# The first graph network of a two-graph kernel as ten units with three weight buffers, with a new order on each engine

### What is the reference?

```python
def gat_layer(x, mask, W, a_src, a_dst, bias, concat):
    xl = (x @ W).reshape(B, N, H, F)
    asrc = einsum('bnhf,hf->bnh', xl, a_src)
    adst = einsum('bnhf,hf->bnh', xl, a_dst)
    e = leaky_relu(asrc[:, :, None, :] + adst[:, None, :, :], 0.2)
    e = where(mask[..., None], e, NEG_INF)
    attn = softmax(e, axis=1)
    return einsum('bsdh,bshf->bdhf', attn, xl)   # concat or mean over heads, + bias
h = elu(gat_layer(x, mask, W1, ...))             # 4 heads
h = gat_layer(h, mask, W2, ...)                  # 1 head
x = layernorm(x + h)
y = x
for l in range(3):                               # single-head attention + feed-forward
    attn = softmax(where(mask, leaky_relu(si[:, :, None] + sj[:, None, :] + attn_b[l]), -inf))
    h = layernorm(y + attn @ y) * g1[l] + beta1[l]
    y = layernorm(h + gelu(h @ W1[l] + b1[l]) @ W2[l] + b2[l]) * g2[l] + beta2[l]
out = layernorm(x + y)
```

### Which lines change?

The eight heads and the two second-layer attentions of the two graphs become ten units in one sequence (unit 6 is the second layer of graph 0, unit 9 that of graph 1), with three weight buffers used by turns. The four integer blocks of each graph's first mask land in the weight stage, before the weights. The first attention vectors are products of TensorE with a transposed copy of the weights, and the second layer's row of source terms is made from the columns of xl2 (four small products) rather than from hT and the weights (eight products per graph). VectorE copies the first turned block of a unit, ScalarE the other three. Graph 1 has its own place for xl. Weight splits are spread over other places, and the last unit stands between the third and the fourth chunk of feed-forward step 0. Every engine's list is written anew; x, xT and the first weights are laid out by partition on the host. The diff, cut:

```diff
+    UNIT_OF_HEAD = (0, 1, 2, 3, 4, 5, 7, 8)
+    UNIT_OF_TWO = (6, 9)
+    BUFFER = (0, 1, 2, 0, 1, 2, 0, 1, 2, 1)
+    BUFFER_BEFORE = (None, None, None, 0, 1, 2, 3, 4, 5, 7)
...
+        def weights(k):
+            return (wt_a, wt_bc[:, 1], wt_bc[:, 0])[BUFFER[k]]
+        def xl_block(b, j):
+            if b == 0:
+                return xl[:, j, :]
+            return (xl_more[:, 0, :], xl_more[:, 1, :], n1[:].rearrange("p i d -> p (i d)"), spare[1][:, 0:2 * D])[j]
...
-        def turned_two(j):
-            return (gat_ps_turn[:, 0], gat_ps_turn[:, 1], ps_two[:, 0], ps_two[:, 1])[j]
+        def row_of(k):
+            return ps_two[:, 0] if k == UNIT_OF_TWO[1] else ps_row[:, k % 2]
...
+            def load_adjT(m):
+                for i in range(NB):
+                    sp.dma_start(stage[:, NB * m + i, :].bitcast(I32), t["adjT"][m, i * P:(i + 1) * P, :])\
+                        .then_inc(s_wst[NB * m + i], 16)
...
+                    else:
+                        sp.wait_ge(s_mask, w // NB * (NB + 1) + w % NB + 1)
                     sp.dma_start(w_stage(w), t["ff_w"][w]).then_inc(s_wst[w % STAGES], 16)
...
-            sp.dma_start(wg1[:], t["gat_w1"].rearrange("(k p) n -> p k n", p=P)).then_inc(s_first_in, 16)
-            for j, name in enumerate(("att_src1", "att_dst1")):
-                broadcast(att1[:, j, :], t[name].rearrange("h f -> (h f)"), s_first_in)
+            sp.dma_start(w1_turned, t["gat_w1T"]).then_inc(s_first_in, 16)
+            sp.dma_start(att1[:], t["att1T"]).then_inc(s_first_in, 16)
             load_xT(0)
-            load_adj(0, range(0, 2))
-            sp.dma_start(bias1[:], t["gat_b1T"]).then_inc(s_const, 16)
+            load_adjT(0)
+            sp.dma_start(wg1[:], t["gat_w1"]).then_inc(s_wg1, 16)
+            sp.dma_start(bias1[:], t["gat_b1T"]).then_inc(s_bias1, 16)
+            load_adjT(1)
             sp.dma_start(wg2[:, :, 0:D], t["gat_w2"].rearrange("(k p) n -> p k n", p=P)).then_inc(s_const, 16)
...
                 broadcast(att2[:, j, :], t[name].rearrange("h f -> (h f)"), s_const)
...
-            load_adj(0, range(2, NB))
             for b in range(B):
-                sp.dma_start(x1[:, b], t["x"][b].rearrange("(i p) n -> p i n", p=P)).then_inc(s_x, 16)
-            load_adj(1, range(0, 2))
+                sp.dma_start(x1[:, b], t["x"][b]).then_inc(s_x, 16)
             load_weights(range(0, STAGES))
+            load_adj(2, range(0, 2))
...
                 broadcast(dst[:].rearrange("p l d -> p (l d)"), t[name].rearrange("l d -> (l d)"), q_const)
-            load_adj(1, range(2, NB))
-            load_adj(2, range(0, 2))
-            load_xT(1)
+            broadcast(b2_in, t["ff_b2"].rearrange("l d -> (l d)"), q_const)
             load_adj(2, range(2, NB))
-            load_adj(3, range(0, 2))
-            load_adj(3, range(2, NB))
-            load_weights(range(STAGES, EARLY))
             sp.wait_ge(s_xl_ps, NB * B)
             broadcast(att_w.rearrange("p l j d -> p (l j d)"), t["attn_w"][1:L].rearrange("l d -> (l d)"), q_const)
-            broadcast(b2_in, t["ff_b2"].rearrange("l d -> (l d)"), q_const)
-            load_weights(range(EARLY, PIECES))
+            load_adj(3, range(0, 2))
+            load_weights(range(STAGES, 12))
+            load_adj(3, range(2, NB))
+            load_weights(range(12, PIECES))
...
+            def keep_v1():
+                dve.wait_ge(s_v_ps, 1)
+                nc.vector.tensor_copy(v1[:].rearrange("p k (j h) -> p k j h", j=2),
+                                      ps_v.rearrange("p k h j -> p k j h")).then_inc(s_v, 1)
...
-                    dve.wait_ge(s_adj[i % 2], 16 * (NB // 2 * m + i // 2 + 1))
-                    nc.vector.tensor_scalar(mask(MASK_SET[m])[:, i, :], adj_in[:, i % 2, :], 0, MASKED,
+                    if m < B:
+                        dve.wait_ge(s_wst[NB * m + i], 16)
+                        source = stage[:, NB * m + i, :].bitcast(I32)
+                    else:
+                        dve.wait_ge(s_adj[i % 2], 16 * (NB // 2 * (m - B) + i // 2 + 1))
+                        source = adj_in[:, i % 2, :]
+                    nc.vector.tensor_scalar(mask(MASK_SET[m])[:, i, :], source, 0, MASKED,
...
+            def masked(k, blocks=range(NB)):
+                b = unit_graph(k)
+                if blocks[0] == 0:
+                    dve.wait_ge(s_row, k + 1)
+                    dve.wait_ge(s_mask, (NB + 1) * (b + 1))
+                    if BUFFER_BEFORE[k] is not None:
+                        dve.wait_ge(s_turn, NB * (BUFFER_BEFORE[k] + 1))
+                    dve.sem_inc(s_past, 1)
+                for i in blocks:
+                    nc.vector.tensor_tensor_reduce(out=weights(k)[:, i, :], in0=row_of(k), in1=mask(b)[:, i, :], scale=1.0,
+                                                   scalar=LOWEST, op0=ALU.add, op1=ALU.max,
+                                                   accum_out=gat_top[:, k % 3, i:i + 1]).then_inc(s_top, 1)
...
-            dve.wait_ge(s_first_in, 16 * 3)
-            dot_products([(v1[:, k, j * HEADS + h:j * HEADS + h + 1], wg1[:, k, h * FH:(h + 1) * FH],
-                           att1[:, j, h * FH:(h + 1) * FH])
-                          for j in range(2) for k in range(DB) for h in range(HEADS)], 0)
...
-            make_mask(0, range(0, 2))
+            keep_v1()
             keep_rows(0)
-            make_mask(0, range(2, NB))
+            make_mask(0, range(NB))
             clear_diagonal(0)
-            prepare_head(0, 0, False, first=True)
-            make_mask(1, range(0, 2))
-            prepare_head(0, 1, False)
-            invert_head(0, 0)
-            make_mask(1, range(2, NB))
+            masked(0)
+            keep_destination(0)
+            shifts(0)
+            masked(1)
+            shifts(1)
+            invert(0)
+            masked(2, range(0, 2))
+            keep_first_turned(0)
+            masked(2, range(2, NB))
+            shifts(2)
+            make_mask(1, range(NB))
             clear_diagonal(1)
-            invert_head(0, 1)
+            invert(1)
+            elu(0)
+            masked(3, range(0, 2))
+            keep_first_turned(1)
+            masked(3, range(2, NB))
+            shifts(3)
+            keep_rows(1)
             dve.wait_ge(s_const, 16 * N_CONST)
             layer_two_terms(0)
-            prepare_head(0, 2, False)
+            invert(2)
+            elu(1)
+            masked(4, range(0, 2))
+            dve.wait_ge(s_bent, NB * HEADS)
+            keep_destination(1)
+            keep_first_turned(2)
+            masked(4, range(2, NB))
+            shifts(4)
             layer_two_terms(1)
-            elu(0, 0)
-            invert_head(0, 2)
-            prepare_head(0, 3, False)
-            invert_head(0, 3)
-            keep_rows(1)
+            invert(3)
+            elu(2)
+            masked(5, range(0, 2))
+            keep_first_turned(3)
+            masked(5, range(2, NB))
+            shifts(5)
             make_mask(2, range(0, 2))
-            elu(0, 1)
-            prepare_head(1, 0, False)
+            invert(4)
+            elu(3)
+            keep_first_turned(4)
             make_mask(2, range(2, NB))
             clear_diagonal(2)
-            elu(0, 2)
-            elu(0, 3)
-            biased_two(0)
-            invert_head(1, 0)
-            prepare_head(1, 1, True)
-            shifts_two(0)
+            prepare_vectors()
+            invert(5)
+            elu(4)
+            keep_first_turned(5)
+            masked(6)
+            shifts(6)
+            masked(7)
+            shifts(7)
+            invert(6)
+            elu(5)
+            keep_first_turned(6)
+            masked(8)
+            shifts(8)
             make_mask(3, range(0, 2))
-            invert_head(1, 1)
-            prepare_head(1, 2, True)
-            make_mask(3, range(2, NB))
-            clear_diagonal(3)
-            elu(1, 0)
-            invert_head(1, 2)
-            prepare_head(1, 3, True)
+            invert(7)
+            keep_first_turned(7)
             norm(0)
-            invert_head(1, 3)
             norm_end(0)
-            elu(1, 1)
             gat_first_terms(0)
             dve.wait_ge(q_small, 16 * SMALL)
             first_own_terms(0)
-            elu(1, 2)
+            invert(8)
+            elu(6)
+            keep_first_turned(8)
             prepare(0)
-            elu(1, 3)
-            biased_two(1)
-            prepare_vectors()
-            shifts_two(1)
+            elu(7)
+            make_mask(3, range(2, NB))
+            clear_diagonal(3)
             attention_inverse(0)
             attention_residual(0, 0)
             attention_norm(0, 0)
             h_lo_part(0, 0)
             h_whole(0, 1)
             h_lo_part(0, 1)
+            masked(9)
+            shifts(9)
+            invert(9)
+            keep_first_turned(9)
             norm(1)
             norm_end(1)
...
+            def gat_keep_turned(k, j):
```

(240 more changed lines are left out.)

447 lines of the change are left out of this document (164 added, 283 removed).

### Where does the old version spend its time?

How to read it: one execution, slowest core, us unless ns; L and a number is a source line. 1 busy time by engine, 2 the same in 40 slices (tenths; PEclk the granted TensorE clock), 3 DMA queues, 4 the chain that set the end, 5 groups by cost and what they waited for, 6 DMA issues and landing times.

```text
span 426.3 us, 5286 instructions; the slowest of 8 cores (419.1 to 426.3 us)
## 1 busy us (share of the span) xinstructions
PE 339.0 (80%) x1744; PEld 258.4 (61%) x1744; DVE 261.8 (61%) x733; ACT 229.4 (54%) x438; POOL 196.9 (46%) x184
## 2 busy tenths in 40 slices
PE   0845468768889788879689889988989898899990
PEld 0213133425447346777579669877877887699880
DVE  0470443765036697377728965892799289758476
ACT  1146276525799656636481685179248806843800
POOL 1002202772042633005544774777378657743972
PEclk9985778978989898999899999999999999999995
DMA  7799700110450010000000200100010000000011
GB/s 153 176 298 169 178 26 2 49 49 0 131 204 1 7 44 0 1 2 0 0 2 0 52 0 2 32 20 1 2 49 2 0 2 0 0 2 3 0 51 49
DMA packets 11723, 18.71 MB, mean 44 GB/s; under 512 B 1712, under 2 KB 4656, under 8 KB 11696
## 3 DMA queue, kind: packets, MB, share of 16 engines
q1 hardware_dynamic: 11696, 18.38, 16.7%
HBM read 17.32 MB, written 1.05 MB: 43 GB/s over the span
## 4 chain that ended last, share of the span: by engine, by line
DVE 26%; issue 16%; PE 14%; POOL 14%; ACT 10%; POOLq 0%; DVEq 0%; ACTq 0%
POOL g_lo L442 6%; PE ps_c L1266 3%; DVE h_lo L798 2%; POOL x_state L456 2%; POOL rstd_q L447 2%; DVE elu_t L788 2%; POOL x_state L453 2%; DVE stats_q L751 2%; DVE ps_d L807 2%; ACT wt_a L1046 2%; PE ps_d L1289 2%; DVE scrap L666 2%; DVE scrap L702 2%; DVE mv_q L755 2%; DVE n L762 1%
## 5 line engine op out<-in xcount | busy, mean ns | idle before, releaser
L442 POOL TENSOR_TENSOR g_lo<-elu_t,g_hi 128x512 fp32r<-128x512 f32 x48 | 63.4, 1347 | 19.9 <-ACT elu_t L1077 19.6
L447 POOL TENSOR_TENSOR rstd_q<-var_q,half 128x2 f32<-128x2 f32 (+1 forms) x27 | 19.3, 715 | 80.2 <-DVE var_q L758 80.1
L1413 PE MATMUL ps_d<-w_hi,g_hi 128*128 128x256 f32 x192 | 49.3, 293 | 6.9 <-ACT g_hi L1077 6.9
L1319 PE MATMUL ps_c<-wtT,xl 128*128 128x512 f32 x64 | 40.2, 732 | 15.1 <-ACT wtT L1017 15.0
L1413 PE MATMUL ps_d<-w_lo,g_hi 128*128 128x256 f32 x192 | 47.7, 285 | 0.0
L1068 ACT CAST h_hi<-elu_t 128x256 fp32r<-128x256 f32 x24 | 9.7, 406 | 64.7 <-DVE elu_t L788 64.2
L1413 PEld LDWEIGHTS ps_d<-w_hi,g_hi 128*128 128x128 f32 x192 | 37.2, 194 | 8.1 <-ACT g_hi L1077 7.9
L422 POOL TENSOR_SCALAR wt_a<-wt_a,inv 128x512 f32<-128x512 f32 x16 | 10.8, 692 | 63.2 <-DVE inv L611 63.2
L1413 PEld LDWEIGHTS ps_d<-w_lo,g_hi 128*128 128x128 f32 x192 | 37.2, 194 | 0.2
L1389 PE MATMUL ps_a<-h_hi,w_hi 128*128 128x256 f32 (+1 forms) x96 | 33.1, 354 | 0.9 <-ACT elu_t L1077 0.9
L807 DVE TENSOR_TENSOR ps_d<-ps_d,x_state 128x512 f32<-128x512 f32 x12 | 8.3, 693 | 41.0 <-POOL x_state L456 33.6
(11 more groups left out here) (142 smaller groups left out, 880.0 us busy)
## 6 DMA issues: line engine op xcount, KB each, us to landing
w_stage<-in_ff_w SPq DMA_DIRECT2D x16, 256.0 KB, 6.8
adj_in<-in_adjT SPq DMA_DIRECT2D x8, 256.0 KB, 9.7
adj_in<-in_adj SPq DMA_DIRECT2D x8, 256.0 KB, 3.3
adj_in<-in_ff_w SPq DMA_DIRECT2D x8, 256.0 KB, 2.7
wg<-in_gat_w SPq DMA_DIRECT2D x2, 512.0 KB, 6.4
xT<-in_xT SPq DMA_DIRECT2D x2, 512.0 KB, 8.0
x<-in_x SPq DMA_DIRECT2D x2, 512.0 KB, 9.2
out<-x SPq DMA_DIRECT2D x4, 256.0 KB, 2.5
```

The lines of the kernel that those rows point to most:

```text
L442: nc.gpsimd.tensor_tensor(g_lo[:, c, :], whole[:, c % 2, :], g_hi[:, c, :].bitcast(F32), ALU.subtract).then_inc(q_glo, 1)
L447: nc.gpsimd.tensor_tensor(rstd[:, which, cols], var[:, which, cols], half[:, cols], ALU.pow)\
L1319: nc.tensor.matmul(ps_acc[:, h % 2, :], xl[:, j, h * FH:(h + 1) * FH], wtT[:, j, :], start=(j == 0), stop=(j == NB - 1)).then_inc(s_mm, 1)
L1413: nc.tensor.matmul(ps_y[:, i // 2, (i % 2) * D:(i % 2 + 1) * D], g_hi[:, c, i * P:(i + 1) * P], w2(w, layer(q), c), start=(c == 0 and w is ...
```

### How fast was the old version?

| what | value |
|---|---|
| time, median of 3 runs | 427.64 us (426.88 to 430.53) |
| the profiled execution's own time | 428.23 us |
| its span on the slowest core | 426.3 us (cores 419.1 to 426.3) |
| busy, share of the span | PE 80%, VectorE 61%, ScalarE 54%, GpSimd 46% |
| data moved | 18.71 MB, mean 44 GB/s |

### What was expected?

Until the first feed-forward product at 192.7 us, hand-overs rather than an engine bound the kernel. An earlier start and ten units of 10 to 11 us bring the fourth chunk 28 us forward: 400 us, between 384 and 417.

### Did it help?

The kernel now needs 1.3% more time.

The kernel became slower: 435.12 us, median of 8 runs (431.3 to 441.35), against 427.92 us (426.38 to 434.16); the ratio is 1.0134, 95% interval 1.0101 to 1.0168. The profiled execution took 431.30 us with a span of 429.6 us on its slowest core, where the kernel before had 428.23 and 426.3.

What follows compares the result with a forecast made beforehand.

Steps and rivals of the forecast that it cites:

- The five later steps are untouched: Feed-forward steps after step 0: the change leaves them as they were, so the 28 us gained earlier stays.
- the start of the fourth chunk of step 0: Feed-forward step 0: its fourth chunk starts near 169 us where it was near 197, counted as 28 us gained.
- The start: Beginning of the kernel: about 6 us earlier, with the mask wait removed and four-block loads and small products replacing sixteen reductions.
- The first network's terms: Units before the feed-forward part: 10 to 11 us each, head 7 near 130 us, first feed-forward product near 150.
- The tenth unit inside step 0: Last unit, placed within feed-forward step 0: leaves TensorE waiting for some 10 us before the fourth chunk.
- The strongest way to no gain: Whole kernel: in-order engines wait crosswise, a unit takes 14 us, the tenth delays step 1's attention; 434 us; slower 0.07.

### Why was the prediction wrong?

The forecast was 400 us, 28 us gained, from a first network run as ten short units, with the later steps left as they are. The kernel took 435 us, 1.3% more than before.

The main cause of the measured outcome is a part of the change that the forecast did not weigh: where the feed-forward weights are split. Twelve pieces in place of sixteen are split before step 0, and steps 1 and 2 get three each where only two can land at once. ScalarE stands 14 us in each of the two steps for the third piece, and the casts behind it come late: the steps take 44.1 and 43.5 us in place of 39.1 and 39.0, 9.5 us in all. Three runs show it. Three pieces in each of the first two steps of the kernel before, and nothing else, made it 2.25% slower (436.65 us, interval 1.6 to 2.9%). Pieces dealt 6, 2, 2, 2 gave step 2 its 39.0 us back (427.8 us in all; step 1 kept 42.7, since GpSimd then had six low parts in a row). And with pieces 12 to 15 split early, all else as changed, both steps took 39.0 us and the kernel 425.62 us, 0.8% under the kernel before (interval 0.3 to 1.3%).

The pieces explain why the kernel became slower, but only about 9 of the 35 us between forecast and measurement. The larger part is the gain itself: without the pieces' cost it was 0.8%, about 3.5 us, not 28.

Point by point:

- "The five later steps are untouched" is the step that failed and turned the sign. The diff moves the weight splits in steps 0 to 2; the list of pieces (4, 3, 3, 2 in place of 2, 2, 2, 2) stood in the full diff, and it should have been held against the two blocks in which the late pieces land, and the wait of each late piece for the low part of the piece two ahead of it.
- The lead was read at the wrong place; this step failed too, and with the small terms of the first network (below) it accounts for most of the 28 us. The forecast took the start of the fourth chunk of step 0 as what the later steps hang on. They hang on graph 1's norm and first attention terms, which wait for the tenth unit. With that unit put ahead of the first three chunks, the first GELU of step 0 came 13.3 us later in the median of the cores and step 1's only 0.8 us later, and no change of the time can be told (ratio 1.0157, interval 1.0054 to 1.026, against 1.0134). So of 26.8 us at the first product, on the slowest core, 9.5 were left when the norm of graph 1 took its last products (183.61 against 193.12 us), and 7.3 at step 1's first GELU. The median of the cores had 4 us there, which is about what the kernel gained once the pieces were out of the way.
- The start was right and too modest: the first row is masked at 16.2 us where it was 24.9 (forecast 6 us earlier, measured 8.7), and VectorE's wait of 14.8 us for graph 1's mask is gone.
- The first network's terms were too small. A unit was forecast at 10 to 11 us (the forecast's own ends, 26 and 115 us, give 11.1); measured from the first unit's exponentials (done at 26.1 us) to the ninth's (121.5) it is 95 us over eight units, 11.9 each. The ninth unit (head 7) ended at 138.8 us on the slowest core (forecast 130), the first product came at 165.9 (forecast 150), so the stretch between took 27.1 us and not 20, and the fourth chunk started at 183.2 (forecast 169; 197.9 before): even there the lead was 14.7 us, not 28. In the stretches from 100 to 110, 125 to 135 and 140 to 150 us the granted clock was 0.52, 0.53 and 0.56, near the lower of its two levels, 1.2 GHz, after TensorE had waited 3.7, 8.5 and 3.1 us; the 32 products of attention 0 took 8.64 us from 148.5 us on and 7.14 before. What the clock and what the hand-overs cost in these terms was not separated.
- The tenth unit inside step 0 was forecast to cost TensorE some 10 us of waiting; it waited 2.7 us for the unit's exponentials, 1.2 for its copies out of PSUM and 3.1 at the third GELU. ScalarE's own wait at that GELU, 8.1 us, gave little when it was removed: with GpSimd's inverse deviation of graph 1 moved behind two low parts, 2.2 us of waiting for GpSimd were left, but ScalarE stood 6.2 us at the fourth chunk for TensorE instead (core 3); step 0 was about 2 us shorter and the whole not surely faster (423.15 us; intervals overlap). What step 0 would take with neither wait is not shown.
- The strongest way to no gain named units of 14 us, a late step 1 and 434 us. The measured 435 us lies next to it by luck: units took 11.9, step 1 began early, and the loss came after it.

Not settled: why each step 4 keeps 0.4 us more than before in all variants of the changed kernel, and how much of the lead between head 7 and the tenth unit's end could be kept by another order. Neither was tried.

### What carries over to other kernels?

When a change rewrites every engine's list, read the lists to the end: side work that was moved out of the changed part lands in stages that were called untouched, and an in-order engine that waits there holds up what stands behind it. Count the pieces of a step against the buffers in which they land, and find what frees a buffer; one piece too many cost 14 us of waiting and 4 to 5 us of time per step here. Measure a lead at the event that the next stage waits for, not at the first product that starts early.

### What did the runs show of the hardware?

- Four scalings of 128x256 by VectorE (SBUF to SBUF) took 5.21 us with GpSimd's subtractions running beside them and 1.38 us without, 3.8 times as long. GpSimd's eight subtractions took 10.67 us meanwhile, 1.33 each, so a scaling beside them took about as long as a subtraction. Sums with two SBUF operands (the first attention terms) took 1.24 to 1.51 us each beside GpSimd and 0.42 alone. Operations that read PSUM, such as the masked row, kept their 0.7 us (0.68 us at 242.6 us in the changed kernel, with subtractions beside it). The Trainium skill, page "Advanced Engine Details and Errata", section "VectorE Performance Modes", says that the second SBUF port of VectorE is shared with GpSimd and that GpSimd's instructions and VectorE's two-port ones hold each other up; the direction agrees with the scalings' rows, though no run shows in which mode they went.
- ScalarE did not pass the stuck cast: two casts of h stood behind it although the data of the first was there about 4 us earlier. The Trainium skill, page "TensorE: Matmul & The Clock Gate", section "Architectural detail: the array is 16× 32×32, not 1× 128×128", calls ScalarE's queue strictly first in, first out; the trace agrees.
